# Raising TensorE's semaphores by a drain behind each group of matmuls in a graph layer

**Trace summary.** How to read it: one execution, slowest core, us unless ns; L and a number is a source line. 1 busy time by engine, 2 the same in 40 slices (tenths; PEclk the granted TensorE clock), 3 DMA queues, 4 the chain that set the end, 5 groups by cost and what they waited for, 6 DMA issues and landing times. The chain is left out here.

```text
span 1982.3 us, 33826 instructions
## 1 busy us (share of the span) xinstructions
PE 1437.4 (73%) x7563; PEld 879.5 (44%) x7563; DVE 1284.8 (65%) x4160; ACT 1054.2 (53%) x3889; POOL 1299.8 (66%) x2146
## 2 busy tenths in 40 slices
PE   2113994576766676667776668673899999999994
PEld 1001552233333333333333333332677777777773
DVE  2003997456555555555556556454599999999997
ACT  1002991133333233333333334233699999999997
POOL 7772002365666656666566666566389999999997
PEclk7556996798878778788788787887899999999997
DMA  7887200121111122111121112130557777777773
GB/s 279 312 297 286 88 0 19 46 78 54 58 54 55 53 61 70 57 56 55 53 76 55 54 55 64 49 126 30 193 183 285 267 281 277 271 283 271 275 285 150
DMA packets 63860, 275.61 MB, mean 139 GB/s; under 512 B 17737, under 2 KB 20211, under 8 KB 39344
## 3 DMA queue, kind: packets, MB, share of 16 engines
q1 hardware_dynamic: 38066, 230.80, 31.3%
q0 software_dynamic: 25136, 43.60, 7.5%
q10 hardware_dynamic: 590, 0.53, 0.1%
HBM read 154.37 MB, written 128.19 MB: 143 GB/s over the span
## 5 line engine op out<-in xcount | busy, mean ns | idle before, releaser
L1131 PE MATMUL bank<-digits,picks 128*128 128x512 f16 x1568 | 447.3, 437 | 247.7 <-DVE picked L925 183.3
L588 POOL DMA_INDIRECT agg_scratch<-scaled,sca_i x390 | 390.5, 1001 | 328.2 <-ACT scaled L713 224.7
L581 POOL DMA_INDIRECT xs<-in_x,src_x x391 | 382.3, 978 | 282.0 <-DVE fin_i L904 162.2
L925 DVE SCALAR_TENSOR_TENSOR picked<-iota_h,src_lo,bank 128x512 f16<-128x512 f16 x392 | 289.2, 739 | 227.5 <-remote 192.0
L691 ACT ACTIVATE he<-bank,b1e_c 128x512 f32<-128x512 f32 x98 | 67.4, 688 | 584.7 <-remote 465.4
L1131 PEld LDWEIGHTS bank<-digits,picks 128*128 128x128 f16 x1568 | 165.4, 108 | 450.1 <-issue 343.1
L622 POOL TENSOR_SCALAR xsc<-xn,rms 128x128 f32<-128x128 f32 x784 | 279.5, 376 | 59.0 <-DVE z L1074 18.6
L843 DVE TENSOR_SCALAR picks<-highq,high_no 128x512 f16<-128x512 f16 x392 | 145.2, 372 | 251.0 <-remote 241.9
L761 ACT ACTIVATE squares<-res 128x128 f32<-128x128 f32 x784 | 260.1, 451 | 0.0
L1108 PE MATMUL bank<-oh_hi,steps 128*128 128x512 f16 x392 | 143.6, 406 | 147.4 <-issue 78.5
L637 POOL TENSOR_SCALAR on<-z,neg_mean,rstd 128x128 f32<-128x128 f32 x564 | 247.2, 451 | 1.5 <-issue 1.5
(11 more groups left out here) (153 smaller groups left out, 2420.5 us busy)
## 6 DMA issues: line engine op xcount, KB each, us to landing
agg_scratch<-zeros SPq DMA_DIRECT2D x48, 1024.0 KB
xn<-in_x SPq DMA_DIRECT2D x48, 1024.0 KB
out<-on SPq DMA_DIRECT2D x48, 1024.0 KB, 4.9
ag<-agg_scratch SPq DMA_DIRECT2D x47, 1024.0 KB, 6.8
highq<-src_high_scratch SPq DMA_DIRECT2D x24, 512.0 KB
ea<-in_edge_attr SPq DMA_DIRECT2D x21, 512.0 KB
xs<-in_x,src_x POOLq DMA_INDIRECT x391
agg_scratch<-scaled,sca_i POOLq DMA_INDIRECT x390
```

Of the source, the lines that this page charges most:

```text
L581: pool.indirect_dma_start(out=xs[:, b % XS, j, :], out_offset=None, in_=x, in_offset=bass.IndirectOffsetOnAxis(ap=src_x[:, t:t + 1], axis= ...
L588: pool.indirect_dma_start(out=agg_rows, out_offset=bass.IndirectOffsetOnAxis(ap=sca_i[:, t:t + 1], axis=0), in_=scaled[:, b % SR, j, :], i ...
L925: return dve.scalar_tensor_tensor(picked[:, j, :, :], iota_h[:, 0:LOW].unsqueeze(1).to_broadcast([P, 2, LOW]), src_lo[:, b * TB + j:b * TB ...
L1131: last = pe.matmul(ps[COUNTS[tile]][:, :], picks[:, s, c, tile * P:(tile + 1) * P], digits[:, c, :, :].rearrange("p d l -> p (d l)"), star ...
```

**Old kernel.**

- time, median of 3 runs: 1987.08 us (1978.38 to 1989.28)
- profiled execution: 1984.03 us, span 1982.3 us, mean granted clock 0.844
- PE, DVE, ACT, POOL busy over the span: 73%, 65%, 53%, 66%
- 700 to 1000 us (edge stage): PE, DVE, ACT, POOL busy: 216.76, 169.88, 107.81, 187.95 us; granted clock 0.82
- 700 to 1200 us: PE's matmuls, by line: L1131 222.7, L1149 59.6, L1160 55.1, L1140 33.6, L1156 19.7 us; 48 of L1156, one a batch

**Task.**

```python
x, src, dst, edge_attr_64 = _rec_inputs()      # x (100000,128), src/dst (50000,), edge_attr (50000,64)
deg = jnp.maximum(jnp.zeros((n,), x.dtype).at[dst].add(1.0), 1.0)
edge_weight = (deg[src] * deg[dst]) ** (-DEG_POWER)            # DEG_POWER 0.5
edge_msg = jax.nn.relu(edge_attr @ W1e + b1e) @ W2e + b2e
messages = (x[src] + edge_msg) * edge_weight[:, None]
agg = jax.ops.segment_sum(messages, dst, num_segments=n)
combined = (1.0 + gin_eps) * x + agg
h = jax.nn.relu(combined @ W1n + b1n) @ W2n + b2n
out = h + x
out = out * jax.lax.rsqrt(jnp.mean(out * out, axis=-1, keepdims=True) + RMS_EPS) * rms_w
return _layernorm(x + out)
```

**Modification.** PE's drain instruction, put behind a group of matmuls, raises the semaphore in place of the group's last matmul. In the counting stage there is one a batch. In the edge stage five increments a batch become three: `inputs_done` stands for the first product and the next transposes, `first_mixed` for the first half of the counts and the message, `second_counted` for the second half.

```diff
-                last.then_inc(counted, 1)
+                pe.drain().then_inc(counted, 1)
...
-                last.then_inc(second_counted if half else first_counted, 1)
+                return last
...
-                last.then_inc(eaT_done, 1)
+                return last
...
-                    pe.matmul(ps[3][:, :], w1e[:, :], eaT[:, s, :], start=True, stop=True).then_inc(h_done, 1)
+                    last = pe.matmul(ps[3][:, :], w1e[:, :], eaT[:, s, :], start=True, stop=True)
                 if live(b + 1, BATCHES):
-                    turn_inputs(b + 1, u + 1)
+                    last = turn_inputs(b + 1, u + 1)
                 if live(b, BATCHES):
-                    pick_counts(b, s, 0)
+                    pe.drain().then_inc(inputs_done, 1)
+                    last = pick_counts(b, s, 0)
...
-                    last.then_inc(m_done, 1)
+                pe.drain().then_inc(first_mixed, 1)
                 if live(b, BATCHES):
                     pick_counts(b, s, 1)
+                    pe.drain().then_inc(second_counted, 1)
...
-            turn_inputs(0, 0)
+            turn_inputs(0, 0).then_inc(inputs_done, 1)
```

The waits follow the new names:

```diff
             def take_inputs(b, u):
-                act.wait_ge(eaT_done, at(b + 1))
-                need(act, h_done, b - 1)
+                act.wait_ge(inputs_done, at(b + 1))
...
-                    act.wait_ge(h_done, at(b + 1))
-                    need(act, m_done, b - 1)
+                    act.wait_ge(inputs_done, at(b + 2))
+                    need(act, first_mixed, b)
...
-                    dve.wait_ge(first_counted, b + 1)
+                    dve.wait_ge(first_mixed, b + 1)
...
-                dve.wait_ge(m_done, b + 1)
+                dve.wait_ge(first_mixed, b + 2)
...
-                need(sp, eaT_done, (b - 1) * EB)
+                need(sp, inputs_done, (b - 1) * EB)
```

More of the change, by code:

```diff
@@ L299, in build @@
         picks_ready = sem("picks_ready")
-        first_counted = sem("first_counted")
+        first_mixed = sem("first_mixed")
         second_counted = sem("second_counted")
@@ L306, in build @@
         ds_ready = sem("ds_ready")
-        eaT_done = sem("eaT_done")
+        inputs_done = sem("inputs_done")
         eaT_ready = sem("eaT_ready")
-        h_done = sem("h_done")
         h_ready = sem("h_ready")
-        m_done = sem("m_done")
         msg_ready = sem("msg_ready")
```

**Estimate beforehand.** In the edge stage GpSimd's issue was taken as the floor, 821 us busy and issuing. From 1987 us, 80 (counting stage) and 150 (edge stage) were subtracted, giving about 1760 us, range 1680 to 1910.

**After the run.** Slower: a run takes 10.5% more time than it did.

The changed kernel takes 2191.03 us (median of 10 runs, 2177.81 to 2204.71), against 1985.25 us before (10 runs): 1.105 times as long, 95% interval 1.101 to 1.109. The span of the profiled execution grew from 1982.3 to 2181.0 us, by 198.7 us; the granted clock of PE stayed (0.844 and 0.842).

A forecast was written before the change was run, and what follows sets the result against it.

The forecast's parts named there:

- PE's increments come long after the matmuls end: Counting and edge stages: engines wait for late PE increments; DVE and ACT lose 81.1 and 82.0 us in counting.
- Matmuls end, but their increments seem held back: Counting and edge stages: increments wait until something follows or a long time passes; a drain should make them prompt.
- The counting stage gets back some 80 us: Counting stage: prompt increments recover most of five waits each of DVE and ACT, some 80 us.
- 98 drains there cost a little of that: Counting stage: the 98 added drains take back only a little of the some 80 us gained.
- The edge stage gets back some 150 of the 225 us: Edge stage: nearer 9 than 8.4 us a batch against 10.4, saving some 150 of 225 us waiting for ACT's scaled rows.
- The node stage is untouched: Node stage: the change does not touch it, and the forecast sum has no term for it.
- The strongest way to the other side: Both stages: results themselves late, 392 drains at some 0.2 us plus joined increments, about 2050 us; slower given 0.10.

**Why the prediction was wrong.**

The main cause: PE stands still in the drains, and that costs some 200 us while nothing becomes prompt. Bare drains at the same four places, raising nothing, took the old kernel from 1992.6 to 2201.5 us (2188.8 and 2214.2); the joined increments without drains took it to 2025.9 us; both together measured 2191.0.

- *PE's increments come long after the matmuls end.* The observation held: DVE and ACT waited up to 21 us for matmuls whose modelled end had long passed.
- *"Matmuls end, but their increments seem held back", so a drain makes them prompt.* This step failed. In the counting stage of the changed kernel drains last up to 21.5 us, and the longest waits of DVE and ACT are still 21 us. So it was not the increment alone that was held back: PE's own drain let go just as late, and made PE stand and wait too. The Trainium skill (Perfetto Trace Analysis, section Tensor Engine Instruction) says that a matmul's end in a profile is estimated, and that its semaphore is raised only once PSUM has acknowledged the writes; the trace agrees on the end, with message matmuls that should have ended at 1008.44 us and a drain behind them that held PE until about 1013.7. Whether the results came late or only PSUM's acknowledgement of them, no row here shows. The end that the prediction took for a fact was a model.
- *The counting stage gets back some 80 us.* It lost 59.5 (its last matmul started at 361.0 us, not 301.5). The rows behind the 80 us began at 100 us; over the stage PE lost 146.4 us in eight pauses, and with the drains still 144.1. Behind the pauses each drain kept PE from going straight on to the next batch: idle spaces of 0.32 and 0.69 us, and 2.0 us a batch instead of 1.34. The 0.67 us make up the 59.5 us with 89 batches, and some 87 of the 98 come behind the pauses. "98 drains there cost a little of that" was the term mis-sized. The Trainium skill (TensorE: Matmul & The Clock Gate, section Step-by-step: what each phase is for) says that PE's sequencer takes the next instruction without waiting for the array to empty; the trace agrees, with tiles 0.33 us apart and no idle time before, and a drain gives just that up.
- *The edge stage gets back some 150 of the 225 us that POOL waits for scaled rows.* It lost 148.9, 12.0 us a batch where 9 was written, and POOL's wait for scaled rows grew from 224.7 to 370.3 us. In an undisturbed batch three drains add 1.13 us (7.31 against 6.18), by estimate 110 us for 97 batches. The rest can't be split cleanly: by one trace each, the joining alone costs 45.9 us of edge stage, and three bare drains without joining cost 179.3, more than both together in the changed kernel.
- *The node stage is untouched.* Nearly so: what follows the last edge product took 626.5 us, 8.5 less than before.
- *The strongest way to the other side*, late results and some 0.2 us a drain, 2050 us, was the right mechanism with too small a price (and its own terms, 392 drains at 0.2 us on 1987, already give 2065 without the joining). It counted the drain and not the start of the next group behind it (0.67 us a batch in the counting stage, 1.13 us in the edge stage), nor that PE can no longer work ahead while a result is late. With one drain a batch in the edge stage 92.7 us were lost there, of which the restart makes up some 39; that the rest is this lost run-ahead fits, but was not isolated. It was given too small a chance, because the same late takes in the trace fitted both readings.

**What to carry to other kernels.**

When a consumer starts long after the modelled end of a matmul, ask first whether the matmul itself completes late, and not its increment alone: find what else is running in just those stretches, and whether moving that away ends the waits. A drain on PE is priced by the restart of the next group (0.67 us a batch in the counting stage here) and by whatever PE can no longer do ahead, for each place and batch, and not by its own instruction; a semaphore on the last matmul of a group costs neither. Joining increments, so that a consumer waits for work that it does not use, is not free either: by itself it cost some 33 us here.

**What was not expected of the hardware.**

In the counting stage PE's matmuls complete up to 21 us late while POOL's indirect gathers run. With the gathers moved behind that stage, the long waits went and its last matmul started at 141.6 us instead of 301.5, beside the same fill with zeros by another queue; ACT's waits for PE then lasted up to 75.7 us in the edge stage, beside the gathers. The Trainium skill (SBUF — State Buffer, section SBUF: two separate sides) says that compute engines' ports and DMA ports can't slow each other; the measurement shows a coupling between PE's completions and these transfers, whatever its route, and the route stays open. Nor was it tried whether the transfers or their issue on POOL cause it; in the kernel before, the last pause went on to 182.4 us, 17 us after POOL's last gather of that stage was issued, so the issuing as the profile shows it is not all of it.
